# Transposed tokens of the first segment scaled by a per-core flag on their way out of PSUM

### What does this kernel compute?

```python
xx = jnp.concatenate([x[:, 1:2, :], x[:, :-1, :]], axis=1) - x   # x is already normalised
xk = x + xx * tm_k                       # the same for xv, xr, xg
k = xk @ Wk.T                            # the same for v, r; g = sigmoid(xg @ Wg.T)
...
def step(S, inp):
    r_t, k_t, v_t = inp
    kv = k_t[..., :, None] * v_t[..., None, :]
    o = jnp.einsum('bhi,bhij->bhj', r_t, S + u[None, :, :, None] * kv)
    S = w[None, :, :, None] * S + kv
    return (S, o)
```

### Which lines change?

Both tiles of the first segment are no longer copied but multiplied by `carry` as they leave PSUM, all columns but the last of the second tile. That last column, which the second segment reads as its column 0, is copied unscaled by an instruction and with a semaphore of its own. The column in front of the first segment is scaled too. The second segment's evictions stay copies.

```diff
                     act.wait_ge(mix_ready["g"], KT * seg(n))
 
-                    act.wait_ge(xnT_ready, n)
+                    act.wait_ge(last_ready, 1)
                     act.copy(xnT[:, :, 0:1], xnT[:, :, T:T + 1]).then_inc(edge_ready, 1)
                 if seg(n):
                     act.wait_ge(edge_ready, seg(n) + 1)
-                act.copy(xnT[:, :, 1 + u * P:1 + (u + 1) * P], src).then_inc(xnT_ready, 1)
+                if seg(n):
+                    act.copy(xnT[:, :, 1 + u * P:1 + (u + 1) * P], src).then_inc(xnT_ready, 1)
+                    return
+
+                act.wait_ge(c_ld, 16)
+                fn(xnT[:, :, 1 + u * P:1 + (u + 1) * P - u], src[:, :, 0:P - u], ACT.Copy,
+                   scale=con["carry"]).then_inc(xnT_ready, 1)
                 if n == 0:
 
-                    act.copy(xnT[:, :, 0:1], src[:, :, 1:2]).then_inc(edge_ready, 1)
+                    fn(xnT[:, :, 0:1], src[:, :, 1:2], ACT.Copy, scale=con["carry"]).then_inc(edge_ready, 1)
+                else:
+
+                    act.copy(xnT[:, :, T:T + 1], src[:, :, P - 1:P]).then_inc(last_ready, 1)
...
                 dve.wait_ge(edge_ready, seg(n) + 1)
+                if n == TT - 1:
+                    dve.wait_ge(last_ready, 1)
                 tt(xx[:, :, a:a + P], xnT[:, :, a:a + P], xnT[:, :, a + 1:a + P + 1],
                    ALU.subtract).then_inc(xx_ready, 1)
```

More of the change, by code:

```diff
@@ L201, in decoder_layer @@
         shift_ready = {k: sem(f"shift_ready{k}") for k in shift}
-        xn_ready, xnT_full, edge_ready, xnT_ready, xx_ready, xb_ready = (sem(n) for n in (
-            "xn_ready", "xnT_full", "edge_ready", "xnT_ready", "xx_ready", "xb_ready"))
+        xn_ready, xnT_full, edge_ready, last_ready, xnT_ready, xx_ready, xb_ready = (sem(n) for n in (
+            "xn_ready", "xnT_full", "edge_ready", "last_ready", "xnT_ready", "xx_ready", "xb_ready"))
         mix_ready = {n: sem(f"mix_{n}") for n in "rkvg"}
```

### Where does the old version spend its time?

One profiled execution on the slowest core, in us unless ns is written; L12 is line 12 of the kernel. 1 busy time (PEld: TensorE's weight loads), 2 busy tenths in 40 slices (PEclk: granted clock), 3 DMA queues, 4 the chain that ended last, 5 costly groups with the idle time before them and its releaser, 6 DMA issues.

```text
span 190.1 us, 2641 instructions; the slowest of 8 cores (173.5 to 190.1 us)
## 1 busy us (share of the span) xinstructions
PE 178.9 (94%) x792; PEld 138.4 (73%) x792; DVE 136.0 (72%) x286; ACT 104.6 (55%) x251; POOL 104.7 (55%) x114
## 2 busy tenths in 40 slices
PE   7499999999999999999999999999999976979993
PEld 7398888688888977887785496889884455877451
DVE  2585948342799443937798699979998899698361
ACT  2115278794559696815699979978420134322400
POOL 8209619783509398052995999966050358252510
PEclk9889888888888888888888888888888887688999
DMA  5999991000000096000000000003000000000011
GB/s 117 284 323 288 229 228 36 2 2 0 0 3 0 12 288 253 3 0 0 0 2 2 0 0 3 0 0 110 3 0 0 2 0 3 2 0 0 2 55 55
DMA packets 3614, 10.97 MB, mean 58 GB/s; under 512 B 656, under 2 KB 1296, under 8 KB 2832
## 3 DMA queue, kind: packets, MB, share of 16 engines
q1 hardware_dynamic: 3600, 10.80, 20.0%
HBM read 10.28 MB, written 0.52 MB: 57 GB/s over the span
## 4 chain that ended last, share of the span: by engine, by line
PE 81%; POOL 4%; DVE 4%; issue 4%; DMA 2%; ACT 2%; DVEq 0%; SPq 0%; POOLq 0%
PE pj L845 35%; PE st L884 9%; PE hs L857 9%; PE st L870 7%; PE bk L895 7%; PE pj L953 4%; POOL rstd L351 2%; DMA x_sb<-x 2%; PE st L826 2%; PE bk L913 1%; PE hs L820 1%; ACT norm L655 1%; PE bk L943 1%; POOL shift L356 1%; DVE st_bn L1133 1%
## 5 line engine op out<-in xcount | busy, mean ns | idle before, releaser
L432 POOL TENSOR_TENSOR oT<-oT,muls 128x448 f32<-128x448 f32 (+6 forms) x28 | 22.4, 800 | 17.0 <-DVE muls L1215 15.3
L423 POOL TENSOR_TENSOR prod<-rT,kd 128x512 f32<-128x512 f32 (+6 forms) x28 | 24.3, 881 | 9.3 <-ACT kd L603 6.7
L1224 DVE TENSOR_TENSOR_SCAN states<-wscan,states 128x544 f32<-128x544 f32 x16 | 21.7, 1377 | 5.3 <-ACT states L640 5.2
L603 ACT ACTIVATE kd<-kT,wpow 128x16 f32<-128x16 f32 (+5 forms) x96 | 24.0, 333 | 2.4 <-POOL prod L423 2.3
L857 PE MATMUL hs<-prod,cc 128*128 128x512 f32 (+1 forms) x40 | 21.8, 649 | 0.2 <-DVE muls L1215 0.2
L351 POOL TENSOR_TENSOR rstd<-var,mhalf 128x1 f32<-128x1 f32 x14 | 9.6, 689 | 20.6 <-DVE var L1142 20.4
L870 PEld LDWEIGHTS st<-vexp,bdk 128*128 128x128 f32 x128 | 18.5, 223 | 2.8 <-issue 2.6
L884 PEld LDWEIGHTS st<-states,bdr 128*128 128x128 f32 x128 | 18.5, 221 | 2.7 <-issue 2.4
L1168 DVE SCALAR_TENSOR_TENSOR mix_sb<-xx,par,xnT 128x256 f32<-128x256 f32 x32 | 15.6, 550 | 5.9 <-PE pj L845 5.8
L870 PE MATMUL st<-vexp,bdk 128*128 128x128 f32 x128 | 18.7, 309 | 0.0
L884 PE MATMUL st<-states,bdr 128*128 128x128 f32 x128 | 18.7, 305 | 0.0
(11 more groups left out here) (130 smaller groups left out, 309.3 us busy)
## 6 DMA issues: line engine op xcount, KB each, us to landing
x_sb<-x SPq DMA_DIRECT2D x4, 256.0 KB, 6.3
w_r<-wrT SPq DMA_DIRECT2D x1, 1024.0 KB, 8.0
w_k<-wkT SPq DMA_DIRECT2D x1, 1024.0 KB, 11.3
w_v<-wvT SPq DMA_DIRECT2D x1, 1024.0 KB, 13.7
w_g<-wgT SPq DMA_DIRECT2D x1, 1024.0 KB, 19.4
w_r<-baseT SPq DMA_DIRECT2D x1, 1024.0 KB, 6.9
w_o<-woT SPq DMA_DIRECT2D x1, 1024.0 KB, 10.3
vctx<-ctxT SPq DMA_DIRECT2D x2, 512.0 KB, 7.4
```

Of the source, the lines that this page charges most:

```text
L423: ins = tt(tile(prod[:, k % RING, a:z], L - d), chunks(rT[:, at(n)])[:, :, d:L], src, ALU.mult)
L432: tt(o[:, :, d:L], o[:, :, d:L], tile(muls[:, mul_ring(n, j) % RING, a:z], L - d), ALU.add).then_inc(added, 1)
L603: ins = fn(tile(kd[:, k % 2, a + c * w:a + c * w + w], L - d), tile(kT[:, at(n), c, :], L)[:, :, 0:L - d], ACT.Copy, scale=by)
L1224: dve.tensor_tensor_scan(rows, wscan[:, c, :], rows, 0.0, ALU.mult, ALU.add).then_inc(s_ready, 1)
```

### What were the times without the change?

| | |
|---|---|
| median of 3 runs | 192.42 us (192.08 to 193.57) |
| the profiled execution's own time | 191.87 us |
| its span on the slowest core (core 4) | 190.1 us |
| spans of the cores 0 to 7 | 189.4, 189.6, 173.5, 175.6, 190.1, 189.1, 174.7, 174.1 us |
| granted clock of the cores 0 to 7 | 0.839, 0.833, 1.0, 1.0, 0.829, 0.837, 0.99, 0.996 |
| busy on core 4: TensorE matmul, its weight load | 94%, 73% |
| busy on core 4: VectorE, ScalarE, GpSimd | 72%, 55%, 55% |
| chain that ended last: share of TensorE | 81% |

### What was expected?

The prediction took the kernel as bound by TensorE where the change acts, at a lowered clock on four of eight cores. 8 us gained less 0.2 us lost gave 192.4 - 7.8 = 184.6 us, range 176 to 192 us.

### Did it help?

New time over old: 0.9251, so faster.

The changed kernel takes 177.88 us (median of 4 runs, 177.27 to 179.49) against 192.32 us; the ratio is 0.9251, 95% interval 0.9187 to 0.9314. That is 14.4 us less, nearly twice the 7.8 us forecast, inside the range of 176 to 192 us.

What follows compares the result with a forecast made beforehand.

Steps and rivals of the forecast that it cites:

- 7.8 us forecast: Whole kernel: 8 us gained from the clock less 0.2 us lost to the copy, 192.4 to 184.6 us.
- The main cause: First segment: 0.81 comes from several cores' electrical load; zeros on flag-0 cores make it fall later, for cores 1 and 5 too.
- The rival: TensorE: clock falls by busy time whatever the operands; only the 0.2 us copy stays, 192.6 us; chance 0.21 for within 1%.
- The step that failed: Second segment: the fall waits for its first projection, 5.6 us; with mixed operands to about 110 us, 8 us gained.
- The first term: First projection to second segment's first one: core 4 took 43.6 us, core 2 38.0 us; gain 5.6 us.
- The second: Second segment's start to about 110 us: mixed zero and full operands bring somewhat more, making 8 us in all.
- The upper bound of 16.6 us: Whole span: if the fall never comes, the gain is up to 190.1 - 173.5 = 16.6 us.
- The 0.2 us for the copy: Tile 1's last column: new ScalarE copy, awaited by VectorE's subtraction ahead of the first mix, adds 0.2 us.
- The level of the clock: Core 4's first projections: 0.81 of 2.4 GHz agrees with a peak-current limiter that takes a die to 13/16.

### Why was the prediction right in direction and too small in size?

- **The main cause, as foretold: zeros, not instructions.** The prediction held that the 0.81 of 2.4 GHz, to which the clock falls on some cores, comes from the electrical load of several cores together, and that zeros on the cores with flag 0 (0, 2, 4 and 6) relieve the others too. With the change's instructions and a scale of 1.0 on all cores the kernel took 192.40 us, as before (ratio 1.0012, 0.9986 to 1.0038), and 33 of 40 pairs of neighbouring cores (0 and 1, 2 and 3, 4 and 5, 6 and 7, which fall together) fell to 0.81; with the zeros it took 177.88 us and 0 of 16 fell. From 20 to 30 us TensorE of core 4 was busy all the time before and after, and finished 40 matmuls at 0.81 and 48 at 1.00. The runs show that the fall depends on the data of both cores of a pair; that the load behind it is an electrical one they do not show.
- **The rival fell.** A clock that follows TensorE's busy time alone would have left the time at 192.6 us. The busy time is the same with zeros, 38.00 us before and 37.98 us after of the 38 us from 12 to 50 us on core 4, and the clock is not.
- **The step that failed: the fall was expected to come in the second segment.** The prediction took 5.6 us for the stretch from the first to the second segment's first projection and a guess of 2.4 us for all that follows, since it expected the second segment's full data to bring the fall. The first term was right: core 4 needed 43.6 us before and 38.0 us after. The second was mis-sized: the fall never came, and the rest of core 4's span gave 134.7 - 125.6 = 9.1 us. With 0.75 us from an earlier start of the first projection, which seems to be chance and not the change (before, the clock of this core was 0.50 from 8 to 10 us, after it was 1.00), that is 5.6 + 9.1 + 0.75 = 15.4 us of span, 190.1 to 174.7 us.
- **What stands in its place: in a kernel whose first projection starts at about 11 us, the clock had fallen by 20 us or stayed up.** With zeros on the flag-0 cores in the first segment's r projection alone (11 to 18 us) the kernel took 176.88 us and none of 12 pairs fell, though everything behind saw full data wherever the products of r did not enter. With full data in r and k, the first two of the four projections, and zeros in v and g, the last two, it took 191.15 us and 5 of 8 pairs fell; the two in the profiled run fell at about 15.5 us and stayed at 0.81 until 150 us at least. Both kernels also left out the shift term of the projections they changed, on all cores, and no run separates the part of that. The changed kernel leaves nothing out and shows the main point alone: the second segment saw full data on all cores, and no pair fell. The upper bound of 16.6 us, a fall that never comes, was the case that came, and the trace before had a hint of it: four cores fell at 16 to 20 us and none later, though the other four worked on full data at 1.00 almost to the end.
- **The unit is a pair of cores.** The prediction counted by several cores without saying which. With zeros on cores 2 and 6 alone, the pairs of cores 2 and 3 and of 6 and 7 never fell in 4 runs, one of the two others did in each, and the time was 192.38 us. Since the time is that of the slowest core, one pair is enough to lose the 14 us; the change works because each pair has a core with flag 0. Over all kernels that had zeros in one core of a pair from the first projection on, 0 of 44 such pairs fell.
- **The 0.2 us for the copy were 0.** The prediction added them for the separate copy of the first segment's last column. It took 0.15 us, and VectorE waited for it, but the r projection was waiting for its weights until 11.04 us anyway.
- **The level of the clock.** The clock fell to 0.81, and cores 0 and 1 fell while 2 and 3 of their die stayed at 1.00. The Trainium skill, "TensorE: Matmul & The Clock Gate", section "Seeing it yourself", has a peak-current limiter at 13/16 that is data-dependent and holds while the load lasts. The level and the role of the data agree with these runs. The Trainium skill says in the same section that the limiter takes the whole die; here the measurement decides for pairs.
- **Still open:** why full data that start at about 11 us bring the fall in over half of the pairs (54 of 92) and full data that start at 25 us or later, after zero products or idleness, in 2 of 40. With the weight transfers held back as well, so that they came up 1 to 3 us after the projection began, 1 of 12 pairs fell. After 16 to 19 us of idleness, 1 of 12 fell too, so a step from little load is not enough. In all those kernels VectorE, ScalarE and GpSimd stood still as the projection began, which they did not before; what that does was not tested.

### What carries over to other kernels?

When the same program shows 0.81 on some cores and 1.00 on others at full busy time, compare the spans of the two kinds: their difference (here 190.1 - 173.5 us) is what the clock costs, and the slowest core pays it. Look at which stretch the fall comes in; work whose result is thrown away, as a first segment that a flag of 0 discards, can cost less clock on zeros than on real numbers, and it may be enough that the stretch in which the fall comes sees them. When such a gain is sized, take the case in which the fall never comes as seriously as the one in which it is put off.

### What did the runs show of the hardware that was not expected?

- The fall to 0.81 came in pairs of neighbouring cores, in changing combinations: of the kernel before at least one pair in each of 23 runs, all four in 2 of them.
- Where a trace shows it, it came 4 to 8.5 us after the start of the first projection, at 15 to 19.5 us, on both cores of a pair within half a microsecond; for cores 4 and 5 of the kernel before that was after this projection had ended. No core in these traces that was at 1.00 after 20 us went to 0.81 later. In the kernels that started that projection 14 us or more later 2 of 40 pairs fell, at a time that no trace shows. Zeros that came after the fall, in the last two projections and the states of one core of each pair, did not undo it in any of the 5 pairs that had fallen.
- What set the time in the profiled run of the kernel after (179.49 us, the longest of four) is a single core's slow start. It was core 3: its r projection began late, after a wait for the weights, at a clock of about half (0.56 over 12 to 14 us, 0.59 over 14 to 16 us). In the same profile core 4's r projection began at 11.04 us and took 7.17 us; core 3's timeline has:

```profile
11.99 8.86 PE L854 MATMUL pj<-mix_sb,w_r 128*128 128x256 f32 x32 [1.95 <-DMA w_r<-wrT]
```

That is 0.95 + 1.69 = 2.6 us of the 3.0 us by which its span of 177.7 us stands over core 4's 174.7 us. In the other three runs the longest span was 175.4 to 176.5 us.
